# A graph network's edge pass: the target table of the sorted tiles in float32 in place of three bfloat16 parts

**Profiler page.** One profiled execution on the slowest core, in us unless ns is written; L12 is line 12 of the kernel. 1 busy time (PEld: TensorE's weight loads), 2 busy tenths in 40 slices (PEclk: granted clock), 3 DMA queues, 4 the chain that ended last, 5 costly groups with the idle time before them and its releaser, 6 DMA issues. The chain is left out here.

```text
span 2223.9 us, 48362 instructions
## 1 busy us (share of the span) xinstructions
PE 1935.2 (87%) x14264; PEld 1455.3 (65%) x14264; DVE 1438.1 (65%) x4661; ACT 646.3 (29%) x1271; POOL 1044.1 (47%) x1015
## 2 busy tenths in 40 slices
PE   6777769999999997388888885999999969999995
PEld 3322215444454544378888865999999859999993
DVE  6999972223231412678888864777777648887875
ACT  0157871112121211233333332333333322111211
POOL 0588850000000000177777734666666447777770
PEclk9678879999999998799999987999999989999998
DMA  3023762000000000654555534777777535555551
GB/s 98 12 59 87 105 103 4 1 0 0 0 0 0 0 0 18 233 148 148 152 151 155 149 100 121 215 217 216 215 215 214 157 105 156 153 155 145 157 148 41
DMA packets 193650, 242.15 MB, mean 109 GB/s; under 512 B 56276, under 2 KB 120047, under 8 KB 192799
## 3 DMA queue, kind: packets, MB, share of 16 engines
q1 hardware_dynamic: 161023, 172.73, 27.6%
q0 software_dynamic: 31840, 57.21, 11.1%
q10 hardware_dynamic: 576, 9.44, 1.1%
HBM read 149.75 MB, written 69.88 MB: 99 GB/s over the span
## 5 line engine op out<-in xcount | busy, mean ns | idle before, releaser
L1514 POOL DMA_INDIRECT rows<-p_dram,src_i x864 | 827.7, 958 | 344.6 <-issue 242.4
L1746 DVE TENSOR_TENSOR agg_t<-psum,agg_t 128x128 f32 x1380 | 394.0, 285 | 185.0 <-PE psum L1625 163.3
L1605 PE MATMUL psum<-w_c,before 128*128 128x128 f32 x1840 | 410.5, 305 | 0.0
L893 PE MATMUL psum<-adj,parts 128*128 (+2 forms) x1750 | 339.9, 352 | 5.3 <-ACT agg L972 4.4
L1594 PE MATMUL psum<-p_sb,pair_src 128*128 x1032 | 228.7, 305 | 104.8 <-DVE pair_dst L1720 63.7
L1679 ACT ACTIVATE rows<-rows 128x512 f32<-128x512 f32 x216 | 136.1, 630 | 575.1 <-DVE rows L1739 572.1
L1730 DVE TENSOR_SCALAR hot_w<-col_f,dst_loc,weight 128x128 f32<-128x128 f32 x864 | 302.5, 354 | 0.5
L1605 PEld LDWEIGHTS psum<-w_c,before 128*128 128x128 f32 x1840 | 282.9, 194 | 0.0
L1266 POOL MEMSET agg_t<- 128x3200 f32 x1 | 2.8, 2765 | 588.3 <-POOLq L1029 588.3
L893 PEld LDWEIGHTS psum<-adj,parts 128*128 128x128 f16 x1750 | 153.0, 98 | 190.9 <-issue 23.6
L1601 PE MATMUL psum<-q_parts,hot_all 128*128 x2592 | 252.5, 220 | 0.0
(11 more groups left out here) (241 smaller groups left out, 2492.5 us busy)
## 6 DMA issues: line engine op xcount, KB each, us to landing
e_dram<-after SPq DMA_DIRECT2D x230, 256.0 KB
before<-e_dram SPq DMA_DIRECT2D x230, 256.0 KB
adj<-stage SPq DMA_DIRECT2D x196, 97.8 KB
pair_rows<-sorted_rows SPq DMA_DIRECT2D x129, 128.0 KB
rows<-p_dram,src_i POOLq DMA_INDIRECT x864
hot_all<-dst_rows ACTq DMA_DIRECT2D x2, 3072.0 KB, 15.1
p_dram<-p_sb SPq DMA_DIRECT2D x6, 384.0 KB
records<-record_of,place_i POOLq DMA_INDIRECT x128
```

Of the source, the lines that this page charges most:

```text
L893: mm = nc.tensor.matmul(psum[:, AGG_BANK, 0:n_cols], parts[:, w, part, :], adj[:, w, cols], start=(w == 0 and part == 0), stop=(w == WINDO ...
L1514: nc.gpsimd.indirect_dma_start(out=rows[:, b % ROWS, m * D:(m + 1) * D], out_offset=None, in_=p_dram, in_offset=bass.IndirectOffsetOnAxis( ...
L1605: mm = nc.tensor.matmul(o, before[:, q % BEFORE, m * P:(m + 1) * P], w_c[:], start=False, stop=True)
L1746: nc.vector.tensor_tensor(a, psum[:, A_BANKS[q % len(A_BANKS)], m * P:(m + 1) * P], a, ALU.add).then_inc(agg_on, 1)
```

**Starting point.**

| what | value |
|---|---|
| time, median of 3 | 2229.63 us (2228.56 to 2231.3) |
| profiled execution | 2226.05 us, span 2223.9 us |
| busy over the span | PE 1935.2 us, DVE 1438.1, POOL 1044.1, ACT 646.3 |
| third pass, 1850 to 2150 us | PE busy 290.11 us, POOL 226.44 us with 237 gathers |
| one-hot builds of a sorted quad (DVE) | 493 ns for the sources, 485 ns for the targets, x129 each |
| conversions of a node stage (ACT) | about 380 ns for a pair of windows; 13 pairs, three stages |

**Computes.**

```python
def layer0(x, edge_index):                      # 5 gated steps (GRU), float32
    row, col = edge_index                       # (src, dst), 50000 edges, 3125 nodes of 128 features
    def step(h, _):
        agg = segment_sum(h[col] @ W_msg.T + b_msg, row)
        gi, gh = agg @ W_ih.T + b_ih, h @ W_hh.T + b_hh
        r, z = sigmoid(gi_r + gh_r), sigmoid(gi_z + gh_z)
        return (1 - z) * tanh(gi_n + r * gh_n) + z * h, None
    return scan(step, x, length=5)

def gnn_layer(src, dst, x, edge_attr, norm, We, be, Wn, bn):
    parts = [x[src], x[dst]] + ([edge_attr] if edge_attr is not None else [])
    e = relu(concatenate(parts, -1) @ We + be)  # one row of 128 for each of 50000 edges
    agg = segment_sum(e * norm[:, None], dst)
    return relu(concatenate([x, agg], -1) @ Wn + bn), e

x = layernorm(x + layer0(x, edge_index))
z, e = gnn_layer(src, dst, x, None, edge_weight, We0, be0, Wn0, bn0)
z, e = gnn_layer(src, dst, z, e, edge_weight, We1, be1, Wn1, bn1)
z, e = gnn_layer(src, dst, z, e, edge_weight, We2, be2, Wn2, bn2)
out = layernorm(x + z)
```

**Patch.** Node stages copy Q from PSUM into a new float32 table `q_sb` on ScalarE; the first bfloat16 part and the residue are then made from `q_sb`. In the edge passes the sorted tiles multiply a float32 one-hot by `q_sb`, once, where they multiplied a bfloat16 one-hot by the three parts; rest tiles stay as they were. Both one-hots of a sorted quad are made by one comparison of 1024 columns in place of two of 512. Three small tiles of the overflow path now lie in the last slot of `after`.

```diff
@@ -1159,6 +1159,7 @@
             "q_parts": sb("q_parts", [P, WINDOWS, 3, D], BF16),
             "agg_t": sb("agg_t", [P, PADDED], F32),
             "p_sb": sb("p_sb", [P, WINDOWS, D], F32),
+            "q_sb": sb("q_sb", [P, WINDOWS, D], F32),
             "dst_loc": sb("dst_loc", [P, REST_STEPS], F32),
             "weight": sb("weight", [P, REST_STEPS], F32),
             "src_i": sb("src_i", [P, REST_STEPS], I32),
@@ -1230,7 +1231,8 @@
         turned_on = sem("turned_on")
         pairs = [range(a, min(a + 2, WINDOWS)) for a in range(0, WINDOWS, 2)] if products else []
         N = len(pairs)
-        q_parts, p_sb = t["q_parts"], t["p_sb"]
+        q_parts, p_sb, q_sb = t["q_parts"], t["p_sb"], t["q_sb"]
+        q_kept = sem("q_kept")
         P_BANKS, U_BANKS = 6, 2
 
         def bank(i, half):
@@ -1299,7 +1301,7 @@
                     pe.wait_ge(x_on, i // 2 + 1)
                 if i >= P_BANKS:
                     pe.wait_ge(p_out, i - P_BANKS + 1)
-                    pe.wait_ge(resid, i - P_BANKS + 1)
+                    pe.wait_ge(q_kept, i - P_BANKS + 1)
                 for k, w in enumerate(pair):
                     mm = nc.tensor.matmul(psum[:, i % P_BANKS, k * 2 * D:(k + 1) * 2 * D],
                                           hT[:, w * P:(w + 1) * P], t["w_ab"][:], start=True, stop=True)
@@ -1327,7 +1329,9 @@
             for i, pair in enumerate(pairs):
                 a, k = pair[0], len(pair)
                 act.wait_ge(product, i + 1)
-                nc.scalar.activation(q_parts[:, a:a + k, 0, :], bank(i, 1), ACT.Copy).then_inc(high, 1)
+                nc.scalar.activation(q_sb[:, a:a + k, :], bank(i, 1), ACT.Copy).then_inc(q_kept, 1)
+                act.wait_ge(q_kept, i + 1)
+                nc.scalar.activation(q_parts[:, a:a + k, 0, :], q_sb[:, a:a + k, :], ACT.Copy).then_inc(high, 1)
                 if update and i % 2 == 0 and i // 2 + U_BANKS < CHUNKS:
                     take_x(i // 2 + U_BANKS)
                 if i >= 1:
@@ -1357,7 +1361,7 @@
                 dve.wait_ge(high, i + 1)
                 if i >= RESIDUES:
                     dve.wait_ge(low, i - RESIDUES + 1)
-                nc.vector.tensor_tensor(residue[:, i % RESIDUES, 0:k, :], bank(i, 1), q_parts[:, a:a + k, 0, :],
+                nc.vector.tensor_tensor(residue[:, i % RESIDUES, 0:k, :], q_sb[:, a:a + k, :], q_parts[:, a:a + k, 0, :],
                                         ALU.subtract).then_inc(resid, 1)
                 nc.vector.tensor_tensor(p_sb[:, a:a + k, :], bank(i, 0),
                                         t["b_rep_e"][:].unsqueeze(1).broadcast_to([P, k, D]),
@@ -1390,18 +1394,16 @@
         after = sb("after", [P, AFTER, WIDE], F32)
         hot_w = sb("hot_w", [P, LAG + 1, QUAD, P], F32)
         pair_rows = sb("pair_rows", [P, LOADED, 2 * WIDE], U8)
-        pair_src = sb("pair_src", [P, PAIRS, QUAD, P], F32)
-        pair_dst = sb("pair_dst", [P, PAIRS, QUAD, P], BF16)
+        pair_hot = sb("pair_hot", [P, PAIRS, 2 * WIDE], F32)
         hot_all = t["hot_all"]
 
         over_rec = sb("over_rec", [P, RECORD], F32)
         over_src = sb("over_src", [P, 1], I32)
         over_win = sb("over_win", [1, 1], I32)
         over_row = sb("over_row", [P, D], F32)[:]
-        over_hot = sb("over_hot", [P, P], F32)[:]
-        over_hot_w = sb("over_hot_w", [P, P], F32)[:]
+        over_hot, over_hot_w = after[:, AFTER - 1, 0:P], after[:, AFTER - 1, P:2 * P]
         over_turned = sb("over_turned", [P, P], BF16)[:]
-        over_in = sb("over_in", [P, P], F32)[:]
+        over_in = after[:, AFTER - 1, 2 * P:3 * P]
         over_out = sb("over_out", [P, P], F32)[:]
 
         w_in = sem("w_in")
@@ -1556,7 +1558,7 @@
             for q in range(SLOTS):
                 i = sorted_of(q)
                 if i is not None and i + LOADED < SORT_QUADS:
-                    sp.wait_ge(pair_on, 2 * (i + 1))
+                    sp.wait_ge(pair_on, i + 1)
                     load_pair(i + LOADED)
                 if e_before is not None and q + BEFORE < SLOTS:
                     sp.wait_ge(spread, q + 1)
@@ -1583,7 +1585,7 @@
                 elif q >= len(E_BANKS):
                     pe.wait_ge(added, rest_of(q - len(E_BANKS)) + 1)
                 if i is not None:
-                    pe.wait_ge(pair_on, 2 * (i + 1))
+                    pe.wait_ge(pair_on, i + 1)
                 elif is_first:
                     pe.wait_ge(hot_t_on, b + 1)
                 if e_before is not None:
@@ -1591,16 +1593,16 @@
                 for m in range(QUAD):
                     o = psum[:, E_BANKS[q % len(E_BANKS)], m * D:(m + 1) * D]
                     if i is not None:
-                        nc.tensor.matmul(o, pair_src[:, i % PAIRS, m, :], t["p_sb"][:, bass.ds(values[m], 1), :],
-                                         start=True, stop=False)
-                        hot, window = pair_dst[:, i % PAIRS, m, :], values[QUAD + m]
+                        src_hot, dst_hot = (pair_hot[:, i % PAIRS, (2 * m + f) * P:(2 * m + f + 1) * P] for f in range(2))
+                        nc.tensor.matmul(o, src_hot, t["p_sb"][:, bass.ds(values[m], 1), :], start=True, stop=False)
+                        mm = nc.tensor.matmul(o, dst_hot, t["q_sb"][:, bass.ds(values[QUAD + m], 1), :],
+                                              start=False, stop=e_before is None)
                     else:
                         s = (b * QUAD + m) * P
-                        hot, window = hot_all[:, s:s + P], values[(b % 2 + 2) * QUAD + m]
-                    for part in range(3):
-                        mm = nc.tensor.matmul(o, hot, t["q_parts"][:, bass.ds(window, 1), part, :],
-                                              start=(part == 0 and i is None),
-                                              stop=(part == 2 and e_before is None))
+                        window = values[(b % 2 + 2) * QUAD + m]
+                        for part in range(3):
+                            mm = nc.tensor.matmul(o, hot_all[:, s:s + P], t["q_parts"][:, bass.ds(window, 1), part, :],
+                                                  start=part == 0, stop=(part == 2 and e_before is None))
                     if e_before is not None:
                         mm = nc.tensor.matmul(o, before[:, q % BEFORE, m * P:(m + 1) * P], w_c[:],
                                               start=False, stop=True)
@@ -1715,10 +1717,8 @@
                 dve.wait_ge(pair_in[i % LOADED], 16 * (i // LOADED + 1))
                 if i >= PAIRS:
                     dve.wait_ge(spread, sorted_slots[i - PAIRS] + 1)
-                for f, hot in enumerate((pair_src, pair_dst)):
-                    row = pair_rows[:, i % LOADED, :].rearrange("p (m f l) -> p m f l", m=QUAD, f=2)[:, :, f, :]
-                    nc.vector.tensor_scalar(hot[:, i % PAIRS, :, :], row, keep["lane_f"][:, 0:1], None,
-                                            ALU.is_equal).then_inc(pair_on, 1)
+                nc.vector.tensor_scalar(pair_hot[:, i % PAIRS, :], pair_rows[:, i % LOADED, :],
+                                        keep["lane_f"][:, 0:1], None, ALU.is_equal).then_inc(pair_on, 1)
 
             def weighted_hot(q, m):
                 i = sorted_of(q)
```

**Predicted.** The prediction took GpSimd's gathers to bound the first and third passes and TensorE the second. It summed +4 us for node stages, +1 in the second pass and -2 in the first to 2232.5 us, range 2224 to 2239.

**Effect.** The kernel needs nearly the same time, 0.41% more.

The changed kernel takes 2237.39 us (median of 12; 2234.19 to 2245.65) beside 2229.1 us for the kernel before: ratio 1.0041, 95% interval 1.0028 to 1.0054, so 8 to 9 us slower. The profiled execution took 2239.61 us, its span is 2237.5 us. Executions of one kernel differ by some us: the two profiles of before and after lie 13.6 us apart in span, the medians 8.3 us.

A forecast was written before the change was run, and what follows sets the result against it.

The forecast's parts named there:

- GpSimd paces the first and the third pass: Edge passes one and three: gathers set the pace, 210 in 265 us and 237 in 300 us; TensorE only holds the second.
- The change leaves the gathers alone: First and third edge passes: the gathers stay as they were, 0.96 us each on GpSimd, the next starting 0.3 us later.
- the merged comparison as 0.2 us of gain for each sorted quad: First pass: VectorE perhaps 0.2 us shorter for each sorted quad, nearly all of it in time that waits for gathers.
- Three float32 products take what one and three bfloat16 ones and one took: Second pass, sorted tiles: 0.67 to 0.69 us after against 0.67 us before; over 172 tiles, 0 to 3 us more.
- The node stages, put at 4 us: Node stages: a further ScalarE copy of 0.37 us makes a pair about 1.1 us, adding about 4 us on the path.
- the same: Whole kernel: the outcome case between faster (0.18) and slower (0.25), given a chance of 0.57.
- Its way to the other side: First and third passes: if they feel TensorE and VectorE more than the gather count says, the time is 2218 us.

**Why the kernel got slower, and where the prediction failed.**

**The main cause.** The change merged two VectorE comparisons of 512 columns (0.49 us each) into one of 1024 (0.76 us). A comparison holds up most of the gathers that it meets until its end: of 152 overlaps in the profile of the changed kernel, 51 gathers that started while it ran ended 0.81 to 0.82 us after its end, and 53 that it met 0.14 to 0.53 us in ended 0.12 to 0.13 us after its end; so a longer comparison can hold them for longer. Gathers overlapped by a comparison went from 1.00 us to 1.08 us in the first pass and 1.12 us in the third, against 0.945 us for the rest. Summed over a pass that is 4.5 us and 7.6 us, and the stretch from the first to the last gather grew by 4.3 us and 5.8 us: some 10 us in two passes. The kernel lost 8.3 us between medians in these runs (0.41% by the ratio) and 12.2 us in a second set (0.62%), where the two stretches grew by 3.0 us and 5.6 us. Such a stretch varies by some 2 us from profile to profile, so this says where most of the loss lies and doesn't settle its last us. With the comparison split in two again, and all else of the change kept, the kernel took 2229.42 us, 1.0011 of the kernel before, where the unsplit one took 2240.76 us on the same chip. That shows the merged comparison to be the cause; that it acts by the held gathers is what the traces show.

**"GpSimd paces the first and the third pass" was right.** With the comparison made by a longer instruction (tensor_tensor, 1.22 us) the two passes lengthened by what their gathers lengthened by, 15.4 us for 15.3 us and 15.7 us for 16.3 us; in the changed kernel by 4.3 us for 4.5 us and 5.8 us for 7.6 us. In the second pass the gathers grew by 6 us too, and the pass by only 1.6 us or 0.5 us in the two profiles, and there TensorE is busy without a break.

**"The change leaves the gathers alone" was the step that failed.** It counted gathers, which stayed at 864, and put the change of their length at nothing; they grew from 958 to 979 ns in the mean, 18 us in all. The trace of before had the sign: there, too, a gather beside a comparison took 1.00 us, up to 1.23 us, and one without took 0.95 us. The prediction took the merged comparison as 0.2 us of gain for each sorted quad; VectorE saved 0.13 us, from 115.4 us to 98.2 us over the 129 quads, where its time didn't count, and GpSimd paid.

**"Three float32 products take what one and three bfloat16 ones and one took" was right.** A sorted tile starts each 0.67 us before and after in the pass that TensorE paces. The product with `w_c` fell from 0.27 to 0.22 us once float32 work went before it, which paid for the 0.05 us by which one float32 product is dearer than three bfloat16 ones. The kernel with float32 products and split comparisons (2229.42 us) and the one with bfloat16 parts (2229.45 us), both with the new node stages, are level.

**The node stages, put at 4 us, were too dear.** With them alone the kernel took 1.0005 of before, 1 us, interval up to 3.6 us; in the traces each stage grew by 0.6 to 0.7 us, 2 us in all. (In one profile of the changed kernel the first stage took 1.9 us more than that, at a granted clock of 0.82 in place of 1.00.) The further copy fills what had been idle time of ScalarE, 0.31 us of each pair: a pair of windows went from 1.00 us to 1.02 us, not to 1.1 us.

**The forecast** of 2232.5 us, 3 us above before, had 2237.4 us inside its range, which ends at 2239 us, and "the same" (within 2%), its likeliest case, is what came. That the range held was partly luck: it left out the held gathers, some 10 us in the profiles, and was saved by its width and by terms that were put too dear, the node stages at 4 us for 2 us. By this account the 5 us between forecast and median are the held gathers, less what the other terms didn't cost. Its way to the other side, 2218 us if the work of TensorE and VectorE counted in full, isn't what its terms add up to either: with 0.04 us for each of 172 tiles and 0.2 us for each of 43 quads in the first pass and 0.2 us a quad in the third it is some 24 us less, about 2210 us with the node stages and the second pass added; 2218 us is about what comes out without the third pass.

**What mechanism holds a gather.** That the hold comes with the comparison and ends with it is shown. What is held isn't visible in a trace. The Trainium skill, "SBUF — State Buffer", section "Who interferes with whom", says that VectorE in a two-port mode and GpSimd exclude each other on a shared pair of ports, for a whole instruction of whoever issues first, and puts the making of descriptors for GpSimd's own DMAs on that pair. That agrees with the tensor_scalar comparison in that a held gather waits for its end (0.94 us becomes 1.47 us); whether this comparison runs in such a mode no trace here shows, and a gather doesn't keep a comparison out for its whole length, as the comparisons that start 0.14 to 0.53 us into one and hold it show. The same section says that an instruction with two inputs in SBUF contends with GpSimd's reads and not with its writes, and infers that making descriptors needs the write side. By that inference alone the kernel with the tensor_tensor comparison should have had gathers of 0.95 us everywhere; they took up to 2.17 us. Yet the rule on reads isn't refuted. The traces show two places where a gather can be held: its beginning, by either instruction, and a stretch from about 0.14 us in, by the tensor_scalar alone (with the tensor_tensor no gather met there took over 1.03 us). A gather takes its row numbers from `src_i` in SBUF, so a read at its beginning and descriptor writes behind it would give just this picture. That is argued, not shown.

**Open.** Shorter pieces than 512 columns weren't tried, nor was another engine for the comparison. The second set of runs shows 0.62% and the first 0.41%; the two intervals overlap (1.0045 to 1.0079 and 1.0028 to 1.0054) and the gathers of the two profiles sum alike, to 844.3 us and 845.6 us, so nothing shows a difference to be explained.

**What to carry to other kernels.**

Where GpSimd issues indirect DMAs back to back, cost a VectorE instruction by how long it can keep a gather waiting, and not only by its own time: a merge that saves VectorE time can lose it on GpSimd. The two comparisons that held gathers here, by tensor_scalar and by tensor_tensor, had all their operands in SBUF; what VectorE's other instructions do to a gather wasn't singled out. Look at the mean of the gathers before and after, not at their count, and at where in a gather the other instruction starts. And three bfloat16 products followed by a float32 one cost what two float32 ones do (0.17 and 0.27 us against twice 0.22 us): measure the start-to-start time of a whole tile.

**What the runs showed of the hardware.**

- A gather of 0.94 us met by a comparison of 1.22 us took 2.17 us, the sum of both: where it is held, it waits in full and isn't merely slowed.
- Gathers that started while a comparison ran (with 0.2 us or more of it left) ended 0.81 to 0.82 us after its end, with the tensor_scalar and with the tensor_tensor.
- A comparison that started 0.14 to 0.53 us into a gather held it as a tensor_scalar (53 cases, ending 0.12 to 0.13 us after it), and from 0.15 us on hardly as a tensor_tensor (96 cases, 1.03 us at most). One that started 0.63 us in or later held none.
- With two comparisons of about 0.49 us in place of one of 0.76 us, no gather took over 1.23 us; with the one, up to 1.49 us.
- A float32 product of 128 columns takes 0.22 us from start to start behind another at full clock, and 0.27 us behind bfloat16 ones.
